# First layer of a cross-attention kernel: weight slabs split on GpSimd in quarters, low parts taken one step later

### Which function is being tuned?

```
# layer 0: x (16, 128, 512), ctx (16, 128, 512), 32 query heads of 16, 8 key/value heads
q = x @ Wq + bq;  k = ctx @ Wk + bk;  v = ctx @ Wv + bv
attn = softmax(q k^T / sqrt(16) + mask)           # per head, 128 x 128
x = layernorm((attn v) @ Wo + bo + x) * gamma + beta
# layer 1: two cross attentions (16 heads of 128, one bias key and value) and an MLP, each with its layernorm
x = x + xattn1(ln1(x), ctx);  x = x + xattn2(ln2(x), ctx)
x = x + gelu(ln(x) @ w_fc1 + b_fc1) @ w_fc2 + b_fc2
```

### What does the change do?

The four slabs that were split in one go on GpSimd, and the key slab that VectorE split at step 6, are now all split by GpSimd in quarters of 256 columns, one quarter a step (two at step 24). The additions of the output bias to X, one a step in steps 0 to 7, now stand in steps 0 to 3 and 8 to 11. VectorE makes the low parts of contexts and queries in the step after the one they were in, ahead of that step's `soft0`. The queries of unit 3 are projected at step 3 instead of 4.

```diff
--- before.py
+++ after.py
@@ -42,7 +42,13 @@
 OWN = 5
 BUFS0 = 4
 
-Q_AT = {0: 2, 4: 3, 8: 4, 12: 5, 16: 6, 20: 7}
+Q_AT = {0: 2, 3: 3, 8: 4, 12: 5, 16: 6, 20: 7}
+
+SPLIT_AT = {4: (0, (0,)), 5: (0, (1,)), 6: (0, (2,)), 7: (0, (3,)), 12: (2, (0,)), 13: (2, (1,)), 14: (2, (2,)), 15: (2, (3,)),
+            16: (1, (0,)), 17: (1, (1,)), 18: (1, (2,)), 19: (1, (3,)), 22: (3, (0,)), 23: (3, (1,)), 24: (3, (2, 3)),
+            25: (0, (0,)), 26: (0, (1,)), 27: (0, (2,)), 28: (0, (3,))}
+PIECES = sum(len(parts) for _, parts in SPLIT_AT.values())
+BO_AT = {0: 0, 1: 1, 2: 2, 3: 3, 8: 4, 9: 5, 10: 6, 11: 7}
 ROWS_AT = {9: (0, 0), 10: (0, 1), 11: (0, 2), 13: (0, 3), 17: (1, 0), 18: (1, 1), 19: (1, 2), 21: (1, 3),
            25: (2, 0), 26: (2, 1), 27: (2, 2), 28: (2, 3)}
 
@@ -160,6 +166,7 @@
         src_hi, src_lo = sem("src_hi"), sem("src_lo")
         const_done = sem("const_done")
         zeros_done = sem("zeros_done")
+        w_piece = sem("w_piece")
         out_done = sem("out_done")
 
         v0_ps, v0_ev, q0_ps, q0_hi, q0_lo = (sem(n) for n in ("v0_ps", "v0_ev", "q0_ps", "q0_hi", "q0_lo"))
@@ -360,6 +367,30 @@
                     nc.gpsimd.tensor_tensor(z, z, RC[:, s % 2, :].unsqueeze(2).to_broadcast([P, KV0, P]),
                                             ALU.mult).then_inc(norm0, 1)
 
+                def pieces(n, parts, s):
+
+                    count = (nv if n in (1, 2) else nq) + (1 if s < 25 else G0)
+                    if parts[0] == 0:
+                        pool.wait_ge(ld[n], count * 16 + 16)
+                        if n == 0:
+                            pool.wait_ge(q0_ps, hf * UNITS0 + (4 if s < 25 else UNITS0))
+                        elif n == 1:
+                            pool.wait_ge(k0_ps, (hf + 1) * TB)
+                        elif n == 2:
+                            pool.wait_ge(v0_ps, (hf + 1) * TB)
+                        else:
+                            pool.wait_ge(o0_ps, hf * ROWS0 + 8)
+                    take_wait(pool)
+                    for c in parts:
+                        cols = slice(c * 256, (c + 1) * 256)
+                        done = sum(len(p[1]) for k, p in SPLIT_AT.items() if k < s) + c - parts[0]
+                        copy_hi(W[:, n, 0, cols], RAW[:, n, cols]).then_inc(w_piece, 1)
+                        pool.wait_ge(w_piece, hf * PIECES + (done + 1))
+                        ins = nc.gpsimd.tensor_tensor(W[:, n, 1, cols], RAW[:, n, cols], W[:, n, 0, cols].bitcast(F32), ALU.subtract)
+                        if c == 3:
+                            ins.then_inc(w_ready[n], 1)
+                            pool.sem_inc(w_hi[n], 1)
+
                 def add_bo_tile(t):
                     if t == 0:
                         pool.wait_ge(ld_bo, hf * 64 + 16)
@@ -386,20 +417,12 @@
                         sub_rows(0, 0)
                     if s + 3 < STEPS0:
                         sub(s + 3)
-                    if s < SEQ:
-                        add_bo_tile(s)
-                    if s == 5:
-                        pool.wait_ge(q0_ps, hf * UNITS0 + 4)
-                        psplit(0, nq + 1)
-                    if s == 16:
-                        pool.wait_ge(v0_ps, hf * 2 + 2)
-                        psplit(2, nv + 1)
-                    if s == 21:
-                        pool.wait_ge(o0_ps, hf * ROWS0 + 8)
-                        psplit(3, nq + 1)
-                    if s == 28:
-                        pool.wait_ge(q0_ps, (hf + 1) * UNITS0)
-                        psplit(0, nq + G0)
+                    if s in BO_AT:
+                        add_bo_tile(BO_AT[s])
+                    if s in SPLIT_AT:
+                        n, parts = SPLIT_AT[s]
+                        pieces(n, parts, s)
+
                 def weights(n, h):
 
                     pool.wait_ge(rc_done, n * 2 + (h + 1))
@@ -1293,20 +1316,17 @@
                 for s in range(STEPS0):
                     if s + 1 < STEPS0:
                         rec0(s + 1)
+                    if s % 4 == 1 and s > 1:
+                        cxlo0(s // 4 - 1)
+                    if s - 2 in Q_AT:
+                        qlo0(Q_AT[s - 2])
                     if s + 3 < STEPS0:
                         soft0(s + 3)
-                    if s % 4 == 0 and s:
-                        cxlo0(s // 4 - 1)
-                    if s - 1 in Q_AT:
-                        qlo0(Q_AT[s - 1])
-                    if s == 9:
-                        dve.wait_ge(bo_added, hf * 8 + 2)
+                    if s in (9, 17):
+                        dve.wait_ge(bo_added, hf * 8 + 1 + s // 17)
                     if s - 1 in ROWS_AT:
                         n, t = ROWS_AT[s - 1]
                         add0(n, t, BA)
-                    if s == 6:
-                        dve.wait_ge(k0_ps, (hf + 1) * TB)
-                        vsplit(1, nk + 1)
                     if s == 29:
                         stats(0, range(BT), x0 + 9)
                         variances(hf * 8, 1e-6)
```

### What did one profiled run look like?

One profiled execution on the slowest core, in us unless ns is written; L12 is line 12 of the kernel. 1 busy time (PEld: TensorE's weight loads), 2 busy tenths in 40 slices (PEclk: granted clock), 3 DMA queues, 4 the chain that ended last, 5 costly groups with the idle time before them and its releaser, 6 DMA issues.

```text
span 2541.9 us, 40583 instructions
## 1 busy us (share of the span) xinstructions
PE 2400.9 (94%) x14896; PEld 2049.5 (81%) x14896; DVE 1253.1 (49%) x2042; ACT 863.9 (34%) x2484; POOL 795.9 (31%) x520
## 2 busy tenths in 40 slices
PE   6888999999999999999978889999999999998999
PEld 5666888888788888877766668888888888887777
DVE  6977333334533333465579763333444333434654
ACT  5864222222422222332258642222223222223311
POOL 4863222223422323220058532232333222332100
PEclk9998999999999999999989999999999999999999
DMA  5001101102110101011140021010120001110110
GB/s 198 10 10 63 50 33 50 41 33 68 35 44 33 41 33 41 30 42 58 67 163 10 10 77 36 33 58 33 41 71 34 34 33 41 41 50 13 59 41 33
DMA packets 34546, 120.16 MB, mean 47 GB/s; under 512 B 3457, under 2 KB 3713, under 8 KB 33409
## 3 DMA queue, kind: packets, MB, share of 16 engines
q1 hardware_dynamic: 34432, 118.69, 13.2%
HBM read 114.48 MB, written 4.19 MB: 47 GB/s over the span
## 4 chain that ended last, share of the span: by engine, by line
PE 84%; DVE 6%; ACT 4%; issue 4%; POOL 1%; DMA 0%; DVEq 0%; SPq 0%; ACTq 0%; POOLq 0%
PE PS L481 71%; PE PS L668 4%; PE PS L684 4%; PE PS L676 2%; PE PS L549 1%; DVE XN L1180 1%; ACT PS L985 1%; ACT AT L985 1%; DVE X L1204 1%; PE PS L659 1%; DVE MX L1185 0%; ACT HF L926 0%; DVE SUM L1190 0%; DVE HF L1180 0%; DVE W L327 0%
## 5 line engine op out<-in xcount | busy, mean ns | idle before, releaser
L481 PE MATMUL PS<-AT,W 128*128 128x512 f32 x2496 | 608.1, 394 | 17.9 <-DVE AT L1272 10.0
L481 PEld LDWEIGHTS PS<-AT,W 128*128 128x128 f32 x2496 | 469.4, 189 | 124.4 <-DVE AT L1272 17.3
L1204 DVE TENSOR_TENSOR X<-PS,X 128x512 f32<-128x512 f32 x416 | 286.2, 690 | 315.5 <-PE PS L481 310.4
L406 POOL TENSOR_TENSOR PR<-PR,RC 128x512 f32<-128x512 f32 x128 | 133.4, 1042 | 984.2 <-DVE RC L1352 984.2
L481 PE MATMUL PS<-CT,W 128*128 128x512 f32 x1584 | 402.8, 403 | 29.8 <-DVE W L327 25.1
L481 PE MATMUL PS<-W,CX 128*128 128x512 f32 x1632 | 407.0, 403 | 13.1 <-DVE X L1204 6.0
L481 PE MATMUL PS<-W,CT 128*128 128x256 f32 (+1 forms) x3264 | 406.7, 284 | 0.0
L481 PEld LDWEIGHTS PS<-W,CT 128*128 128x128 f32 x3264 | 394.8, 191 | 1.6 <-issue 0.8
L481 PEld LDWEIGHTS PS<-W,CX 128*128 128x128 f32 x1632 | 302.2, 189 | 86.3 <-DVE X L1204 10.6
L481 PEld LDWEIGHTS PS<-CT,W 128*128 128x128 f32 x1584 | 293.3, 191 | 90.1 <-DVE W L327 25.5
L1016 ACT ACTIVATE CX<-PS,VEC 128x512 fp32r<-128x512 f32 x128 | 88.1, 688 | 671.9 <-PE PS L684 671.9
(11 more groups left out here) (108 smaller groups left out, 2438.3 us busy)
## 6 DMA issues: line engine op xcount, KB each, us to landing
RAW<-in_wq SPq DMA_DIRECT2D x44, 512.0 KB, 4.4
RAW<-in_wo SPq DMA_DIRECT2D x44, 512.0 KB, 3.2
RAW<-in_wk SPq DMA_DIRECT2D x40, 512.0 KB, 3.2
RAW<-in_wv SPq DMA_DIRECT2D x40, 512.0 KB, 3.7
X<-in_x SPq DMA_DIRECT2D x2, 2048.0 KB, 8.9
BVR<-in_bv_rows SPq DMA_DIRECT2D x8, 512.0 KB, 3.5
out<-X SPq DMA_DIRECT2D x4, 1024.0 KB, 4.2
BIASVR<-in_biasv_rows SPq DMA_DIRECT2D x6, 512.0 KB, 4.9
```

What stands on the lines that cost most here:

```text
L406: nc.gpsimd.tensor_tensor(PR[:, :, 0:P], PR[:, :, 0:P], RC[:, 0, 0:BT].unsqueeze(2).to_broadcast([P, BT, P]), ALU.mult).then_inc(norm_done, 1)
L481: ins = nc.tensor.matmul(out, lhs(c, a), rhs(c, b), start=(k == 0), stop=(k == total - 1))
L1204: V_.tensor_tensor(X[:, tile, :], PS[:, bank, :], X[:, tile, :], ALU.add).then_inc(done, 1)
```

### What were the times without the change?

| what | value |
| --- | --- |
| median of three runs | 2549.89 us |
| the profiled execution | 2543.76 us, span 2541.9 us |
| TensorE busy | 2400.9 us (94%) |
| VectorE busy | 1253.1 us (49%) |
| ScalarE busy | 863.9 us (34%) |
| GpSimd busy | 795.9 us (31%) |
| high parts of slabs on GpSimd | 112 instructions, mean 1140 ns |
| low parts of slabs on GpSimd | 112 instructions, mean 2388 ns |

### What was predicted before the run?

The chain handing each first-layer step between engines, not TensorE, was taken to bound it. Gains of 5, 3 and 3 us less 2 gave about 9 a half, 18 in all: 2549.9 to 2532 us, 8 in 10 within 2520 to 2543.

### What happened to the run time?

Run time went down by 1.4%.

The changed kernel takes 2512.78 us (median of four runs, 2512.3 to 2513.7), against 2549.7 us before: a ratio of 0.9861 with a 95% interval of 0.985 to 0.9873, some 36 us less. The prediction had the side right and half the size: it said 2532 us, and its range ended at 2520.

The account below looks back on a forecast made before the run.

Parts of the forecast that it names:

- the side: Whole kernel: faster by over 0.2% at 0.84, within 0.2% at 0.09, slower at 0.07.
- the contexts' low parts: First-layer steps: low parts, made behind the next step's sum, find ScalarE's high part ready; 3 us a half gained.
- Half the wait: VectorE's 6.4 us wait in seven places for ScalarE, counted half because ScalarE is nearly full: 3 us a half.
- The key slab: VectorE's 5.2 us split in the first layer, moved to GpSimd in four pieces: 5 us a half gained.
- The output slab: First layer: its split no longer waits 2.8 us for TensorE's rows, only a quarter in the way: 3 us a half.
- The 2.0 us of VectorE's sum: First layer: VectorE's next sum stands 2.0 us for GpSimd behind the output slab's split; part of that slab's 3 us.
- The charge for GpSimd: First layer: 3.4 us more key-slab work, a piece before the next normalisation in 19 steps; 2 us a half lost.
- The forecast's worst case: Pieces of 0.9 us don't fit GpSimd's gaps, lengthening 19 steps: 17 us a half lost, about 2562 us; slower 0.07.

### Why was the prediction half of it?

**The main cause is the contexts' low parts.** Moving the low parts of contexts and queries one step later, and nothing else, took the kernel before from 2548.3 to 2527.75 us, 20.5 of the 36 us; putting them back into the changed kernel cost 22.6 us. With the queries' low parts alone put back it cost 0.6 us, within the scatter, so it is the contexts. (ScalarE makes the high part of a context, and VectorE the low part from it.) The prediction gave this 3 us a half, 6 in all. That is the step that failed, and it failed twice.

*Half the wait.* The trace of the kernel before showed VectorE waiting 6.4 us a half for ScalarE's high parts, and the prediction counted half of it, because ScalarE was nearly full. But VectorE stood there for an order, not for a rate: the low part was asked for right behind the instruction that makes the high part, and one sum and one reciprocal later the high part is there. With the low parts alone moved, VectorE's wait fell from 6.4 to 0.7 us a half (in the changed kernel, whose steps are shorter, to 2.8), and 5.3 us a half came out of the steps, not 3.

*Nothing for who stands behind the wait.* On VectorE the addition of output rows to X comes after the low part, and TensorE may fill that bank again only after the addition. TensorE waited 6.4 us a half for those additions in the kernel before, 1.5 with the low parts alone moved and 0.9 in the changed kernel; the prediction never spoke of that wait. The last of the seven contexts shows it by itself: with that one low part put back, TensorE waits 2.50 us instead of 0.63 and the kernel takes 7.2 us more, a third of what all the low parts cost, although the steps add up to the same. Behind that place TensorE sets the time: in the changed kernel it is busy for all of the 200 us from 400 us on. How the 20.5 us divide between VectorE's wait and TensorE's is not shown, since no run moves one without the other.

**The key slab was counted too high.** This error has the other sign and made the whole come out nearer than its parts. The prediction read 5.2 us off VectorE's copy and subtraction of that slab and counted 5 us a half for taking them away. Taken away alone, in the kernel before, they gave nothing clear of the scatter (2547.71 us): GpSimd's whole split of the query slab stood at the same place, and TensorE waited 4.23 us for the normalisation behind it. The query slab in quarters alone gave nothing either (2547.7 us). Both together gave 7.2 us (2541.7 us), 3.6 us a half. Back on VectorE in the changed kernel the slab cost 7.3 us, the same 3.6 a half. The duration itself was not VectorE's alone either: with GpSimd idle, the same two instructions take 0.68 and 1.23 us later in the trace of the kernel before, and 3.1 us in all where they are put back into the changed kernel.

**The output slab came out near its forecast, but only alone.** 3 us a half were forecast; splitting it one step later in the kernel before gave 6.5 us in all (between 3 and 8 by the interval of the ratio). On top of the late low parts it gave 2.1 us, hardly clear of the scatter, so it can't simply be added to the others. The 2.0 us of VectorE's sum that the prediction put down to GpSimd are by their row a wait for ScalarE; ScalarE's instruction had itself waited 2.54 us for GpSimd's subtraction, so the reading holds.

**The charge for GpSimd doesn't show as a loss.** 2 us a half were set against the gain because GpSimd gets the key slab's work and a quarter stands before a normalisation in 19 steps. No run takes this term by itself. A quarter took 1.1 us and not the 0.9 that were reckoned, yet quarters cost less than whole slabs: with these at the same places the changed kernel takes 7.7 us more, with halves the same as with quarters. The forecast's worst case, 0.9 us lost at each of 19 steps, didn't come, but it isn't far: doing the subtraction of every quarter twice, an estimated 29.2 us of work (40 times 0.73 us), makes the kernel 22.4 us slower.

**The sum.** The runs can be put in a row, each with more of the change: low parts later, 2527.75 us; output slab at step 22 as well, 2525.68; key slab on GpSimd and the other slabs and bias additions at their new places, still whole, 2520.51; quarters, 2512.78. From 2548.5 that is 20.7, 2.1, 5.2 and 7.7 us, 35.7 in all. They must add up, since each is a difference between neighbours, and the third is several edits at once. The order seems to matter: the output slab comes out at 6.5 us if it is first and at 2.1 if it is second. How much of each part is TensorE's clock (below) stays open; no run holds the clock fixed.

### What carries over to other kernels?

A wait in a list is worth more than its length if other engines stand behind the engine that waits: read who waits for that engine's next instruction, and look at the last occurrence, which here made a third of the loss. Before a long instruction is priced by its row, look at what the other engines do in the same microseconds: where two are held up at one place, taking one away gives nothing, and an instruction that runs beside another may be long only for that; the same instruction elsewhere in the trace tells its own length. When an operand is asked for right after it was ordered, try asking one step later: here it took no work away and gave the largest part of the gain.

### What did the runs show of the hardware?

VectorE and GpSimd slow each other. VectorE's copy and subtraction of a 128x1024 slab took 0.68 and 1.23 us with GpSimd idle. In the kernel before they took 2.41 us beside GpSimd's subtraction of a whole slab and 2.80 us beside a normalisation and a subtraction of maxima, which themselves took 2.34 and 1.80 us instead of 1.90 and 0.83. In the changed kernel with the key slab back on VectorE they took 1.36 and 1.73 us; GpSimd's subtraction of maxima took 1.27 us there and its quarter copy 1.38 us instead of 0.40. In both kernels VectorE's copy ends 0.54 to 0.56 us and its subtraction 1.08 to 1.09 us after the GpSimd instruction that was running when it started. This reads as if the two took turns; no run tests it apart. The Trainium skill's page "GPSIMD Engine Reference", section "Key points", says that GpSimd shares its SBUF interfaces with VectorE, with contention when VectorE has two SBUF inputs or uses a two-port mode. The rows of the subtraction, which has two such inputs, agree; whether the copy uses two ports no row shows.

TensorE's granted clock goes with the scatter. The kernel with the output slab split one step later took 2536.8 us in the run with a granted clock of 0.987 and 2547.7 us in the one with 0.979; the changed kernel had 0.987 in all four runs, which lie within 1.4 us, while in one series the kernel before had 0.979 to 0.983 where it took 2552.6 to 2544.1 us. The windows of the kernel with the key slab alone on GpSimd show the half level, 1.2 GHz, behind TensorE's wait of 4.23 us:

```profile
72.00:78.00 6.00, 1.13 (x28) 0.65 (x22) 5.54 (x7) 4.05 (x16) 5.92 (x4) 0.93 0.12 29
78.00:84.00 6.00, 5.84 (x48) 4.53 (x52) 2.58 (x4) 3.89 (x13) 6.00 (x7) 0.50 0.15 62
84.00:90.00 6.00, 6.00 (x76) 4.63 (x76) 4.81 (x7) 5.62 (x16) 4.81 (x4) 1.00 0.00 1
```

TensorE is busy 1.13 us of the first 6, and at 0.50 of its clock in the next 6, where the eight transposes that it had waited for take 1.97 us instead of 1.03: here a wait is paid once as idle time and again in slow matmuls. The Trainium skill's page "TensorE: Matmul & The Clock Gate", section "What's actually happening", says that the throttled state is the default and that activity releases it. These rows agree: the clock fell behind the wait, and after 5.84 us of work at 0.50 it was at 1.00.
